# Reordering in a four-layer cross-attention kernel: the last MLP's order, the banks of the first two value products, and VectorE's order in the second layer

### What does this kernel compute?

```python
for layer in (0, 1, 2):            # 16, 32 and 16 heads
    a = softmax(q(x) @ k(ctx).T * scale + mask) @ v(ctx)
    x = x + tanh(gate) * (a @ Wo)          # layer 0
    x = layernorm(x + a @ Wo) * g + b      # layer 1
    x = x + a @ Wo; x = x + gelu(ln(x) @ fc) @ proj   # layer 2
for i in (1, 2):                   # layer 3: 16 heads of 128, one extra key and value
    x = x + cross_attention_i(ln_i(x), ctx)
x = x + gelu(ln(x) @ w_fc1 + b_fc1) @ w_fc2 + b_fc2   # the last MLP
```

### What was edited?

It has six parts: (1) in the last MLP the last batch's fourth hidden quarter is issued before the projection of the batch before; (2) the last batch's two token tiles are projected into two banks, and each has its own residual on VectorE and its own store; (3) the LayerNorm statistics of batch 2 for the last MLP are taken in step j = 32, and GpSimd's inverse root of them in step 31; (4) the products of the first two value quarters go to score banks 0 and 1; (5) the transpose for the first MLP's batch 0 is issued ahead of the last unit's probabilities; (6) in the second layer, the first slot (u = 8) begins with the residual on VectorE, and in slots u = 13 and 14 the last tile's maxima come before `unit_normal` on VectorE, and its shift before the sums of tile 2 on GpSimd.

```diff
+        def value_bank(i, q):
+            return fbank[q] if i < 2 else step_banks(i - 2)[2 + q]
+        def last_bank(b, t):
+            return work[2] if b == B - 1 and t == 1 else work[b % 2]
...
-            for b in range(B):
+            for b in range(B - 1):
                 e.wait_ge(d_mr, B + b + 1)
                 nc.sync.dma_start(y[:, TT * b:TT * (b + 1), :], xb(b)).then_inc(s_out, 16)
-            e.wait_ge(s_out, 16 * B)
+            for t in range(TT):
+                i = TT * (B - 1) + t
+                e.wait_ge(d_mr, 2 * B + t)
+                nc.sync.dma_start(y[:, i:i + 1, :], x[:, i:i + 1, :]).then_inc(s_out, 16)
+            e.wait_ge(s_out, 16 * (B - 1 + TT))
...
+                if u == NU - 1:
+                    mlp_source(0)
                 if tiles:
                     probs_transposed(tiles[0])
-                if u == NU - 1:
-                    mlp_source(0)
...
                 for q in range(2):
-                    if q == 0:
+                    if i < 2:
+                        e.wait_ge(a_lk, 2)
+                        e.wait_ge(d_vl, 2 * (i - 1) + q + 1)
+                    elif q == 0:
                         third_free(j)
                         e.wait_ge(d_kl, 2 * keys_before(j + 1) - 1)
                     else:
                         fourth_free(j)
                         e.wait_ge(d_kl, 2 * keys_before(j + 1))
-                    bank = step_banks(j)[2 + q]
+                    bank = value_bank(i, q)
...
                 last_hidden(b, 2)
-                if b == 1:
+                if b in (1, B - 1):
                     last_hidden(b, 3)
                 last_projected(b - 1)
-                if b > 1:
+                if 1 < b < B - 1:
                     last_hidden(b, 3)
             last_projected(B - 1)
...
                 if len(tiles) == 4:
+                    if u == B:
+                        unit_residual(u - 2)
                     tile_max(*tiles[0])
                     tile_shifted(*tiles[0])
-                    unit_residual(u - 2)
+                    if u > B:
+                        unit_residual(u - 2)
...
                     tile_sums(tiles[0][0])
+                    if 2 * B - 3 <= u < 2 * B - 1:
+                        tile_max(*tiles[3])
                     unit_normal(u - 1)
-                    if u < 2 * B - 1:
+                    if u < 2 * B - 3:
                         tile_max(*tiles[3])
...
                 if j == 4 * B:
+                    last_norm(2)
                     last_affine(1)
                     hidden_low(0, 0)
...
                 if b + 2 < B:
-                    last_norm(b + 2)
+                    if b > 0:
+                        last_norm(b + 2)
                     last_normal(b + 2)
...
-            mlp_residual(2 * B - 1)
+            for t in range(TT):
+                e.wait_ge(pe_f2, 2 * B + t)
+                e.wait_ge(p_xm, 2 * B)
+                v.tensor_tensor(xb(B - 1)[:, t, :], last_bank(B - 1, t)[:, t * D:(t + 1) * D], xb(B - 1)[:, t, :],
+                                ALU.add).then_inc(d_mr, 1)
...
-                    if u == 2 * B - 1:
+                    if u >= 2 * B - 3:
                         tile_shifted(tiles[3][0])
                         tile_sums(tiles[2][0])
+                    else:
+                        tile_sums(tiles[2][0])
+                        tile_shifted(tiles[3][0])
+                    if u == 2 * B - 1:
                         continue
...
                 elif j == 4 * B - 1:
                     weight_low(1, 2)
+                    rstd(("m3", 2), TT)
                     weight_low(1, 3)
```

More of the change, by code:

```diff
@@ L1000, in tile_scores @@
                     e.wait_ge(a_g, 4 * B)
+                    e.wait_ge(d_vl, 4)
                 else:
@@ L1132, in last_projected @@
                     for f in range(FC):
-                        last = products(work[b % 2][:, t * D:(t + 1) * D],
+                        last = products(last_bank(b, t)[:, t * D:(t + 1) * D],
                                         [v[:, f, t * P:(t + 1) * P] for v in hid_parts[b % 2]],
                                         [w[:, f, :] for w in w2_parts], f == 0, f == FC - 1)
-                last.then_inc(pe_f2, 1)
+                    if t == TT - 1 or b == B - 1:
+                        last.then_inc(pe_f2, 1)
             for i in range(2):
@@ L1616, in value_low @@
                     e.wait_ge(a_pv, 2 * i + q + 1)
-                    v.tensor_tensor(both_values(i, q, 1), step_banks(i - 2)[2 + q][:, :].rearrange("p (b d) -> p b d", b=2),
+                    v.tensor_tensor(both_values(i, q, 1), value_bank(i, q)[:, :].rearrange("p (b d) -> p b d", b=2),
                                     both_values(i, q, 0).bitcast(F32), ALU.subtract).then_inc(d_vl, 1)
@@ L2060, in value_products @@
                     e.wait_ge(pe_pv, 2 * i + q + 1)
-                    act(both_values(i, q, 0), step_banks(i - 2)[2 + q][:, :].rearrange("p (b d) -> p b d", b=2),
+                    act(both_values(i, q, 0), value_bank(i, q)[:, :].rearrange("p (b d) -> p b d", b=2),
                         ACT.Copy).then_inc(a_pv, 1)
@@ L2284, in gpsimd @@
                     tile_sums(tiles[1][0])
-                    if u == 2 * B - 1:
+                    if u >= 2 * B - 3:
                         tile_shifted(tiles[3][0])
                         tile_sums(tiles[2][0])
+                    else:
+                        tile_sums(tiles[2][0])
+                        tile_shifted(tiles[3][0])
+                    if u == 2 * B - 1:
                         continue
-                    tile_sums(tiles[2][0])
-                    tile_shifted(tiles[3][0])
                     if ended[0] == 1:
@@ L2372, in gpsimd @@
                     weight_low(1, 2)
+                    rstd(("m3", 2), TT)
                     weight_low(1, 3)
             for b in range(B):
-                if b >= 2:
+                if b > 2:
                     rstd(("m3", b), TT)
```

### What does the profiler show before the change?

How to read it: one execution, slowest core, us unless ns; L and a number is a source line. 1 busy time by engine, 2 the same in 40 slices (tenths; PEclk the granted TensorE clock), 3 DMA queues, 4 the chain that set the end, 5 groups by cost and what they waited for, 6 DMA issues and landing times.

```text
span 989.4 us, 20036 instructions
## 1 busy us (share of the span) xinstructions
PE 953.5 (96%) x8028; PEld 822.3 (83%) x8028; DVE 737.7 (75%) x1259; ACT 574.4 (58%) x1193; POOL 360.8 (36%) x413
## 2 busy tenths in 40 slices
PE   6999999999998998999999999999999999999997
PEld 5777566556776998998999999999999999889997
DVE  5878999899999788565776677877666766786542
ACT  3557788787876654364545455444544554465552
POOL 2332689898641333011212222431122212282210
PEclk9999999999999999999999999999999999999999
DMA  8302000000000500034233224331222121200001
GB/s 307 106 2 86 1 2 1 2 1 1 2 1 1 204 31 2 1 130 146 74 100 107 84 96 163 108 102 48 86 87 78 51 86 46 83 1 12 23 22 33
DMA packets 31268, 62.30 MB, mean 63 GB/s; under 512 B 4420, under 2 KB 9288, under 8 KB 30536
## 3 DMA queue, kind: packets, MB, share of 16 engines
q1 hardware_dynamic: 31176, 61.02, 18.0%
HBM read 58.91 MB, written 2.10 MB: 62 GB/s over the span
## 4 chain that ended last, share of the span: by engine, by line
PE 80%; DVE 8%; ACT 4%; POOL 4%; issue 4%; DMA 0%; POOLq 0%; DVEq 0%; ACTq 0%
PE work L947 11%; PE work L801 7%; PE work L803 6%; PE work L802 6%; PE work L1060 6%; PE scores L801 6%; PE scores L803 6%; PE scores L802 6%; PE work L1024 5%; PE work L722 3%; PE work L656 3%; PE work L1042 3%; PE work L780 2%; PE work L764 2%; PE work L545 2%
## 5 line engine op out<-in xcount | busy, mean ns | idle before, releaser
L1632 DVE TENSOR_REDUCE smax<-scores 128x16 f32<-128x1024 f32 x32 | 39.2, 1224 | 110.9 <-PE scores L803 110.9
L2179 POOL TENSOR_SCALAR stat<-stat 128x2 f32<-128x2 f32 (+2 forms) x50 | 12.0, 240 | 287.1 <-DVE stat L1206 285.8
L947 PE MATMUL work<-ctxT,w 128*128 128x128 f32 x960 | 112.6, 275 | 0.2 <-DVE all_values L1617 0.2
L947 PEld LDWEIGHTS work<-ctxT,w 128*128 128x128 f32 x960 | 109.9, 192 | 0.8 <-issue 0.8
L2356 POOL TENSOR_TENSOR probs<-probs,smax 128x1024 f32<-128x1024 f32 x22 | 42.2, 1918 | 115.6 <-DVE smax L1657 115.6
L2043 ACT ACTIVATE all_keys<-work 128x512 fp32r<-128x512 f32 x64 | 38.2, 598 | 76.2 <-PE work L1024 76.2
L801 PE MATMUL work<-all_values,pT_l_high 128*128 128x256 f32 x256 | 74.9, 293 | 1.2 <-DVE pT_l_low L1625 1.2
L801 PE MATMUL scores<-all_keys,src_l_high 128*128 128x256 f32 x256 | 74.1, 290 | 0.0
L803 PE MATMUL work<-all_values,pT_l_low 128*128 128x256 f32 x256 | 71.7, 280 | 0.0
L803 PE MATMUL scores<-all_keys,src_l_low 128*128 128x256 f32 x256 | 71.7, 280 | 0.0
L802 PE MATMUL work<-all_values,pT_l_high 128*128 128x256 f32 x256 | 71.6, 280 | 0.0
(11 more groups left out here) (213 smaller groups left out, 3048.1 us busy)
## 6 DMA issues: line engine op xcount, KB each, us to landing
w<-in_l_wk SPq DMA_DIRECT2D x32, 512.0 KB, 4.1
w<-in_l_wv SPq DMA_DIRECT2D x32, 512.0 KB, 5.0
w<-in_l_wq SPq DMA_DIRECT2D x8, 512.0 KB, 5.6
w<-in_l_wo SPq DMA_DIRECT2D x8, 512.0 KB, 5.9
x<-in_x SPq DMA_DIRECT2D x1, 2048.0 KB, 14.5
pair<-in_l_wo SPq DMA_DIRECT2D x4, 512.0 KB, 3.3
out<-x SPq DMA_DIRECT2D x8, 256.0 KB, 2.1
pair<-in_xT SPq DMA_DIRECT2D x1, 1536.0 KB, 8.7
```

Source lines behind the costliest of these rows:

```text
L947: last = mm(bank[:, h * P:(h + 1) * P], w[:, c, h * K3:(h + 1) * K3], ctxT[:, c, p * P:(p + 1) * P], start=(c == 0), stop=(c == DC - 1))
L1632: v.tensor_reduce(m, s3, X, ALU.max).then_inc(d_lmax, 1)
```

### How fast was the old version?

| | before |
|---|---|
| median of 3 runs | 992.18 us (990.4 to 992.23) |
| the profiled execution: time, span | 991.19 us, 989.4 us |
| busy: TensorE, VectorE | 953.5 us (96%), 737.7 us (75%) |
| busy: ScalarE, GpSimd | 574.4 us (58%), 360.8 us (36%) |
| chain that ended last: TensorE, VectorE | 80%, 8% |
| granted TensorE clock | 0.998 |

### What was predicted before the run?

TensorE, busy for 96% of the span at full clock, was taken to bound the kernel, so only its waits could be won: 2.4 + 0.4 + 0.9 + 1.3 + 0.5 = 5.5 us, 992.2 - 5.5 = 986.7 us, range 984.8 to 989.0.

### What happened to the run time?

Run time stayed within half a per cent, down by 0.49%.

| | before | changed |
|---|---|---|
| median | 992.08 us (5 runs, 990.4 to 992.23) | 987.09 us (5 runs, 985.84 to 987.46) |
| ratio, 95% interval | | 0.9951 [0.9936, 0.9965] |
| profiled execution: time, span | 991.19 us, 989.4 us | 987.23 us, 985.4 us |
| mean granted TensorE clock of it | 0.998 | 0.998 |

What follows compares the result with a forecast made beforehand.

Steps and rivals of the forecast that it cites:

- The last wait goes whole: Before the last projection: with the last quarter issued ahead of the previous projection, TensorE's whole 2.36 us wait goes, 2.4 us won.
- The end behind the last matmul: Kernel's end: the residual of 0.69 us is halved and the last store is half as large, 0.4 us won for both.
- The third transpose of the last MLP: Last MLP: its 0.89 us wait for a normalisation goes, as statistics move into VectorE's idle time of step 32, 0.9 us.
- The value banks: First two value products: in score banks they need not wait 0.75 us each for the key banks; 1.3 of 1.5 us counted.
- The residual first in slot 8: Slot 8: the residual fits VectorE's 1.55 us idle time; TensorE's 1.41 us wait goes, but only 0.5 us stays won.
- Slots 13 and 14: Slot 14: the 1.36 us wait goes, but unit_normal comes 2.4 us later: zero. Slot 13: ScalarE busy throughout, nothing.
- The early transpose of the first MLP: First MLP, batch 0: issuing it early only lengthens the wait for the low part of its source, zero.
- The clock: Whole kernel: TensorE's clock is granted in full, so only waits in its own row can be won.
- The strongest case for the other side: unit_normal's 2.4 us delay in both slots holds output products and later slots; VectorE absorbs later gains: 994.4 us; slower 0.02.

### Why was the prediction right in its sum and wrong in its steps?

The forecast was 986.7 us, faster; measured were 987.09 us, 5.0 us under before. The main cause of the outcome is that TensorE's waits and the end behind its last matmul grew shorter by a net 2.7 to 2.9 us, most of all by the waits of the first two value products, 1.6 us. About 2 us more of the medians go with TensorE's clock, which stood at half less often in the changed kernel. The 2.9 us are the difference of runs at full mean clock: five such runs of the kernel before (988.64 to 989.03 us, mean 988.8) against only two of the changed one (985.84 and 986.05 us). The 2 us are what is left of 5.0 us; that they are the clock's is supported by counts of runs and not measured by itself. The parts read from the traces add up to 2.7 us: 0.7 us in the first slot of the second layer, 1.6 us for the value products, 0.5 us for the early statistics, 1.0 us for the order of the last MLP and 0.7 us behind the last matmul are won, and 1.8 us are lost in slots 13 and 14 of the second layer.

- **The last wait goes whole, 2.4 us.** This step failed: with the last batch's fourth hidden quarter issued early, I said, TensorE would not wait at all before the last projection. The quarter's matmuls, gelu and high part did come early, but its low part stands in VectorE's program behind the residual of the batch before, which waits for that batch's projection. The wait shrank from 2.36 to 1.43 us, and 1.0 us was won. In the changed kernel with the low part put ahead of the residual no wait was left, and it took 984.39 us; at full clock that is 1.6 us less than the changed kernel.
- **The end behind the last matmul, 0.4 us.** The last residual and the last store are halved. The mechanism was right, the term too small: 0.7 us, of which 0.27 us are the residual (0.69 to 0.42 us). The rest lies behind it: from issue to landing the last store took 2.1 us with 256 KB and 1.7 us with 128 KB.
- **The third transpose of the last MLP, 0.9 us.** The statistics it needs were to be taken earlier at no cost. The term was too large. Its wait of 0.89 us went, and a wait of 0.60 us for a low part ahead of it, but TensorE waited 1.08 us anew for the low part of batch 1's source. VectorE began that one 2.3 us sooner than before, at 890.10 us, but it took 1.78 us and not 0.68, beside two additions of GpSimd that ran for 3.02 us. Net 0.5 us.
- **The value banks, 1.3 us.** With the first two value products in score banks, their waits of 0.75 us were to go, less something for VectorE's work behind them. Right, and the discount wasn't needed: 1.6 us. Alone on the kernel before, this part showed the same 1.6 us in the trace, and the kernel took 989.31 us.
- **The residual first in slot 8, 0.5 us.** The mechanism was right: the wait of 1.41 us went, and waits of 0.32 and 0.44 us came up at the end of the slot, since VectorE has no gap for the rest of it. Net 0.7 us. The profiled execution was 0.2 us early already before this slot, which is no part of it.
- **Slots 13 and 14, zero.** This step failed. I saw that `unit_normal`, VectorE's normalisation, comes later behind the last tile's maxima and TensorE's output product waits for it, and set that against the wait of 1.36 us for the last tile's exponentials, which goes. The new wait is 2.06 us, not 1.4, and I left out GpSimd: with its shift ahead of its sums it idles 2.99 us for the maxima in slot 13, where before it did sums in that time. So in slot 14 TensorE lost 0.6 us more ahead of the output product, in short waits for ScalarE's results, and VectorE's sum ahead of `unit_normal` waited 2.26 us for GpSimd, not 1.57. The whole price is 1.8 us without any effect of the clock, from the profile of a run at full clock. How it is shared between the two reorderings was not measured. The changed kernel with the two slots back in their old order took 985.32 us.
- **The early transpose of the first MLP, zero.** Right: the shift is 1.4 us on both sides of it, at 300 and at 400 us.
- **The clock.** The prediction said that TensorE's clock is granted in full and counted waits only. This step failed. In the profiles a mean clock of 0.998 is one stretch of 3.4 us at half speed, worth up to 1.5 us; a mean of 0.997 or less then means more of it. The kernel before ran at 0.997 or less in 24 of 41 runs, the changed kernel in none of 5. Over all kernels with the old order of the last MLP it was 32 of 59 runs, over all with the new order 1 of 19. With the old order put back into the changed kernel it was 5 of 10; that kernel took 989.09 us, 2.0 us over the changed one where the longer wait alone is 0.9 us, and its profile shows the half clock in the last projection, begun inside the wait of 2.36 us.

So the sum came out within 0.4 us by luck, as errors nearly cancelled: 1.4 us too much for the last wait, 0.4 us too much for the transpose and 1.8 us of loss missed in slots 13 and 14, against some 2 us from the clock and 0.8 us of terms sized too low. The strongest case for the other side that I named, the delayed `unit_normal`, was real, and cost 1.8 us instead of 5.

What stays open: at full clock, the runs with the two slots in the old order (984.78, 985.24 and 985.32 us) are only 0.8 us faster than the changed kernel's two, where the trace says 1.8 us. The profiled executions also differ by up to 1.2 us at 13 us from their start, ahead of any changed instruction, so runs this few don't tell these apart, and the 2.9 us at full clock carry the same doubt. There is no profile of a run at 0.997; that the second stretch of the kernel before lies in the last projection is inferred from the counts and from one of the four profiles with the old order, the other three of which had their one stretch in the first MLP.

### What carries over to other kernels?

When matmuls are moved ahead to hide a chain behind them, follow that chain through every engine's program: a link stays late if it stands behind an instruction that waits for the very work it was moved ahead of. When one engine's instruction goes ahead of another's, write down who waits for the one put back, on all engines, and look for an engine that must now idle for an input ahead of work it could have done. And compare runs at the same mean clock before reading a difference of one or two microseconds as work saved; a wait that is cut may pay twice, in itself and in the clock behind it.

### What did the runs show of the hardware?

In a kernel in which TensorE is busy for 96% of the span, I had expected a clock granted in full. Seven of the eight profiles show one stretch of 3.4 us at half clock ahead of the last matmul, each next to a single wait of TensorE. The clock fell at 216.4 us inside a wait of 2.06 us, at 976.6 us inside one of 2.36 us, in four profiles at 400.0 to 401.4 us, some 0.5 to 1.4 us behind the end of one of 1.75 to 1.78 us, and at 387.1 us, 1.1 us behind one of 1.76 us. The same waits left the clock alone in other executions: the changed kernel with the last low part first has the wait in slot 14 too, 2.07 us, and full clock in all windows there. The Trainium skill's page "TensorE: Matmul & The Clock Gate" says, in the section on the HAM clock gate, that the array's clock is halved to 1.2 GHz according to how busy the array has recently been; the trace agrees in kind, with a granted clock of 0.52 to 0.76 in the windows that hold such a stretch and 1.00 in the others. The page "Perfetto Trace Analysis" of the Trainium skill advises, under Matmul Optimizations, to execute matmuls back to back, since the engine scales its power with how much it is used; here fewer stretches at half clock are, by the remainder above, worth about 2 us of 5.

What such a stretch cost depended on what stood behind it: 1.5 us at 401 us and 1.4 us in the last projection, where no later wait took it up, but next to nothing at 387 us, where the following wait of 1.78 us shrank to 0.31 us, and some 0.4 us in slot 14 (a loss of 2.2 us there with the stretch, 1.8 us without).

The clock's first rise differs too: it came 12.3 us after the start in the profile of before, 11.6 us in that of the changed kernel and 9.7 us in that with the last low part first. At 13 us, before any changed instruction ran, the last was 1.2 us ahead of before and 1.0 us ahead of the changed kernel.

An instruction of VectorE can take much longer beside GpSimd: the low part of 128x512 elements took 1.78 us while two additions ran on GpSimd (3.02 us together, where single ones elsewhere in the last MLP took 1.3 us), and 0.63 to 0.69 us in its other seven places in the changed kernel. That the two slow each other is the plain reading of these rows; no run separates it from other causes.
